# Splitting the last output-weight subtraction and reordering the last feed-forward batch in an attention kernel

**Profile.** One profiled execution on the slowest core, in us unless ns is written; L12 is line 12 of the kernel. 1 busy time (PEld: TensorE's weight loads), 2 busy tenths in 40 slices (PEclk: granted clock), 3 DMA queues, 4 the chain that ended last, 5 costly groups with the idle time before them and its releaser, 6 DMA issues.

```text
span 829.9 us, 12653 instructions
## 1 busy us (share of the span) xinstructions
PE 822.9 (99%) x4220; PEld 700.7 (84%) x4220; DVE 588.0 (71%) x974; ACT 386.4 (47%) x957; POOL 261.8 (32%) x239
## 2 busy tenths in 40 slices
PE   9999999999999999999999999999999999999998
PEld 7888888888888888888888888888888888888897
DVE  6865835845757787777677767776777677787663
ACT  5643643532552455844544454444444444463221
POOL 0000000000000002955555555555555555362121
PEclk9999999999999999999999999999999999999999
DMA  8446546748976447376666666666666655740011
GB/s 310 183 154 202 173 152 213 206 152 184 223 264 193 143 165 250 135 219 191 200 202 196 178 205 205 185 182 208 204 186 182 207 180 159 259 154 1 14 39 51
DMA packets 122144, 147.53 MB, mean 178 GB/s; under 512 B 12640, under 2 KB 77024, under 8 KB 121824
## 3 DMA queue, kind: packets, MB, share of 16 engines
q1 hardware_dynamic: 122080, 146.72, 57.6%
HBM read 96.34 MB, written 50.34 MB: 177 GB/s over the span
## 4 chain that ended last, share of the span: by engine, by line
PE 95%; DVE 1%; issue 1%; POOL 1%; ACT 1%; DMA 0%; SPq 0%; DVEq 0%; POOLq 0%
PE ps L1250 17%; PE ps L1252 17%; PE ps L1251 17%; PE ps L1391 7%; PE ps L1393 7%; PE ps L1392 7%; PE ps L1358 7%; PE ps L1303 6%; PE ps L1442 1%; PE ps L1440 1%; PE ps L1441 1%; PE ps L1480 1%; PE ps L1479 1%; PE ps L1478 1%; PE ps L1259 1%
## 5 line engine op out<-in xcount | busy, mean ns | idle before, releaser
L606 ACT ACTIVATE part<-ps 128x512 f32<-128x512 f32 x138 | 82.5, 598 | 296.1 <-PE ps L1252 296.1
L514 POOL TENSOR_TENSOR probs<-probs,row_scale 128x512 f32<-128x512 f32 x64 | 67.6, 1056 | 183.2 <-DVE row_scale L1108 183.0
L514 POOL TENSOR_TENSOR bias_mask<-room,mask_neg 128x512 f32<-128x512 f32 x64 | 74.5, 1164 | 123.3 <-DMA room<-bias 123.3
L1391 PE MATMUL ps<-wo_hi,at_hi 128*128 128x512 f32 x256 | 102.5, 400 | 0.3 <-DVE resid L1054 0.3
L754 ACT ACTIVATE probs<-probs,neg_max 128x128 f32<-128x128 f32 x256 | 99.2, 391 | 3.3 <-DVE neg_max L1095 3.3
L1393 PE MATMUL ps<-wo_hi,at_lo 128*128 128x512 f32 x256 | 100.2, 391 | 0.0
L1392 PE MATMUL ps<-wo_lo,at_hi 128*128 128x512 f32 x256 | 99.6, 389 | 0.0
L1054 DVE TENSOR_TENSOR resid<-ps,resid 128x512 f32<-128x512 f32 x128 | 85.0, 685 | 20.1 <-PE ps L1393 20.0
L1250 PE MATMUL ps<-wide_hi,kw_hi 128*128 128x512 f32 x224 | 96.6, 431 | 0.1
L1252 PE MATMUL ps<-wide_hi,kw_lo 128*128 128x512 f32 x224 | 87.9, 392 | 0.0
L1250 PE MATMUL ps<-wide_hi,c_hi 128*128 128x512 f32 x224 | 87.2, 389 | 0.3 <-DVE wide_lo L830 0.3
(11 more groups left out here) (133 smaller groups left out, 1698.4 us busy)
## 6 DMA issues: line engine op xcount, KB each, us to landing
k_room<-stage SPq DMA_DIRECT2D x64, 256.0 KB, 2.2
v_room<-stage SPq DMA_DIRECT2D x64, 256.0 KB, 2.5
room<-k_room SPq DMA_DIRECT2D x64, 256.0 KB, 2.8
room<-v_room SPq DMA_DIRECT2D x64, 256.0 KB, 3.8
kraw<-wqk SPq DMA_DIRECT2D x30, 512.0 KB, 5.1
turn_room<-blocks_t SPq DMA_DIRECT2D x224, 64.0 KB, 1.8
probs_t<-turn_room SPq DMA_DIRECT2D x56, 256.0 KB, 4.0
room<-wv SPq DMA_DIRECT2D x16, 512.0 KB, 6.0
```

Source lines behind the costliest of these rows:

```text
L514: return nc.gpsimd.tensor_tensor(o, a, b, op)
L606: return nc.scalar.activation(o, i, ACT.Copy)
L1391: pe.matmul(ps_o[i][:, :], ah, wh, start=(h == 0), stop=False)
```

**Starting point.**

| | before |
|---|---|
| time, median of 3 runs | 831.74 us (831.59 to 834.42) |
| profiled execution, its own time | 831.66 us |
| its span | 829.9 us |
| PE busy | 822.9 us (99%) |
| DVE busy | 588.0 us (71%) |
| ACT busy | 386.4 us (47%) |
| POOL busy | 261.8 us (32%) |
| granted PE clock | 1.0 |

**Reference program.**

```python
# attention, on hidden = layernorm(x):
x = _rmsnorm(hidden_states, ln_weight)
h_q = (x @ w_q.T).reshape(b, lq, H, DH)
h_k = (key_value_states @ w_k.T).reshape(b, lk, H, DH)
h_v = (key_value_states @ w_v.T).reshape(b, lk, H, DH)
score = jnp.einsum('bqhd,bkhd->bhqk', h_q, h_k) + position_bias[None]
score = jax.nn.softmax(jnp.where(m, score, -jnp.inf), axis=-1)
score = jnp.where(m, score, 0.0)
attn = jnp.einsum('bhqk,bkhd->bqhd', score, h_v).reshape(b, lq, H * DH)
y = hidden_states + attn @ w_out.T
# feed-forward, on layernorm(x + y):
result = jnp.einsum('bsi,oi->bso', x, W) + b
scores = jnp.einsum('bsed,bsed->bse', q, k) / math.sqrt(DK)
w = jax.nn.softmax(scores, axis=-1)
h = jnp.einsum('bsi,eri->bser', x, A)
combined = jnp.einsum('bse,bser,eor->bso', w, h, Bm)
out = (x + y) + result + combined
```

**Patch.** Five things are changed. The warm-up matmuls multiply a tile of zeros that DVE sets first, in place of the identity that POOL builds, and there are 9 in place of 8. V's last operand is rounded by ACT ahead of two evictions in unit 4. In the last head pair `wo_lo` is made in two halves (one head each) in blocks 2 and 3, behind `at_low`, in place of whole in block 2 ahead of `at_low`; one of the two additions of output block 58 moves ahead of the wait for the last exponentials. In the feed-forward layer the last batch's q, k and adapter products stand between the two halves of the W products of the batch before, with ACT's and DVE's orders to match. Two semaphores of one pair of transfers become one.

```diff
-WARM = 8
+WARM = 9
...
             for n in range(PLAIN, Q0 + 1):
+                m, ks = wide_steps(n)
+                if n == 4:
+                    wide_high(m, ks[0])
                 u3_copy(n)
                 if n < Q0:
                     t1_copy(n + 1)
-                m, ks = wide_steps(n)
-                for k in ks:
-                    wide_high(m, k)
+                if n != 4:
+                    for k in ks:
+                        wide_high(m, k)
                 c21_copy(n)
...
-            for b in range(B):
+            def first_parts_out(b):
                 act.wait_ge(fa_done, b + 1)
                 if b >= 2:
                     act.wait_ge(u_done, b - 1)
...
+            for b in range(B):
+                if b < B - 1:
+                    first_parts_out(b)
                 act.wait_ge(route_max, b + 1)
...
+                if b == B - 2:
+                    first_parts_out(B - 1)
                 act.wait_ge(ut_done, b + 1)
...
-                dve.wait_ge(stat_in, 16)
+                dve.wait_ge(stat_moved, 48)
...
+            nc.vector.memset(part_u3[:, 0:P], 0.0).then_inc(zeros_ready, 1)
             for i in range(4):
                 plain_low(i)
...
-            def wo_low(g):
+            def wo_low(g, heads=slice(0, 2)):
                 dve.wait_ge(wo_hi_done, g + 1)
                 if g >= 2:
                     dve.wait_ge(o_done, 2 * NB * (g - 1))
-                sub(wo_lo[:, g % 2].rearrange("p h n -> p (h n)"), wo_raw,
-                    wo_hi[:, g % 2].rearrange("p h n -> p (h n)")).then_inc(wo_lo_done, 1)
+                raw = wo_raw.rearrange("p (h n) -> p h n", h=2)
+                sub(wo_lo[:, g % 2, heads], raw[:, heads], wo_hi[:, g % 2, heads]).then_inc(wo_lo_done, 1)
...
-                if j == (3 if g < G - 1 else 2):
+                if j == 3 and g < G - 1:
                     wo_low(g)
...
                 if s >= LAG:
                     at_low(s - LAG)
+                if g == G - 1 and j >= 2:
+                    wo_low(g, slice(j - 2, j - 1))
+                if s == BLOCKS - 1:
+                    add_output(BLOCKS - 6, (0,))
                 dve.wait_ge(exp_done, s + 1)
...
-            add_output(BLOCKS - 6)
+            add_output(BLOCKS - 6, (1,))
...
-                else:
+                elif b < B - 1:
                     u_low(b - 1)
...
+                if b == B - 1:
+                    u_low(b - 1)
                 dve.wait_ge(route_exp, b + 1)
...
-            pe.wait_ge(consts_ready, 1)
+            pe.wait_ge(zeros_ready, 1)
             for i in range(WARM):
-                pe.matmul(ps[7][:, 0:P], ident[:, :], ident[:, :], start=True, stop=True)
+                pe.matmul(ps[7][:, 0:P], part_u3[:, 0:P], part_u3[:, 0:P], start=True, stop=True)
...
-                    pe.wait_ge(wo_lo_done, g + 1)
+
+                    pe.wait_ge(wo_lo_done, g + 1 if g < G - 1 else G + 1)
...
+            for b in range(B):
+                if b < B - 1:
+                    first_parts(b)
                 if b > 0:
                     pe.wait_ge(u_done, b)
...
                 for c in range(C):
+                    if b == B - 2 and c == C // 2:
+                        add_adapters(b - 1)
+                        first_parts(B - 1)
                     yh, yl = yt(b)[c]
...
-                if b > 0:
+                if b > 0 and b != B - 2:
                     add_adapters(b - 1)
```

More of the change, by code:

```diff
@@ L217, in build @@
         early_in, xt_in = sem("early_in"), sems("xt_in", 4)
-        stat_out, stat_in = sem("stat_out"), sem("stat_in")
+        stat_moved = sem("stat_moved")
         k_in_sem, v_in_sem = sems("k_in", 4), sems("v_in", 4)
@@ L223, in build @@
         stored = sem("stored")
+        zeros_ready = sem("zeros_ready")
         ident_zero, consts_ready, mask_ready = sem("ident_zero"), sem("consts_ready"), sem("mask_ready")
@@ L413, in _ @@
                         sp.dma_start(stat_room[0, B * P * i:B * P * (i + 1)].rearrange("(b p) -> p b", p=P),
-                                     t, allow_slow_non_contiguous=True).then_inc(stat_out, 16)
+                                     t, allow_slow_non_contiguous=True).then_inc(stat_moved, 16)
                 if n == 20:
-                    sp.wait_ge(stat_out, 32)
-                    sp.dma_start(room[:, 4096:6144], stat_room.to_broadcast([P, 2 * B * P])).then_inc(stat_in, 16)
+                    sp.wait_ge(stat_moved, 32)
+                    sp.dma_start(room[:, 4096:6144], stat_room.to_broadcast([P, 2 * B * P])).then_inc(stat_moved, 16)
                 if n in (22, 24):
@@ L1456, in _, with first_parts @@
             pe.wait_ge(fq_lo_done, 1)
-            for b in range(B):
+            def first_parts(b):
                 pe.wait_ge(yt_lo, b + 1)
```

**After the run.** The kernel needs nearly the same time, 0.24% less.

| | before | after |
|---|---|---|
| time, median of 16 runs each | 831.59 us | 829.59 us |
| lowest to highest | 830.12 to 834.42 us | 828.08 to 830.82 us |
| ratio after / before, 95% interval | | 0.9976 (0.9970 to 0.9982) |
| profiled execution: time, span | 831.66, 829.9 us | 829.91, 828.1 us |
| PE busy | 822.9 us | 822.5 us |

What follows compares the result with a forecast made beforehand. The prediction took TensorE to bound the kernel, busy 822.9 of 829.9 us. From 831.7 us it took 1.5 us (1.2 and 0.3), with perhaps 0.2 us coming back: 830.4 us, range 829.4 to 832.0.

Steps and rivals of the forecast that it cites:

- The main cause: Last head pair: at_lo first, wo_lo in halves and one early resid addition remove TensorE's two waits, gaining 1.2 us.
- The term of 1.2 us: Last head pair: the listed TensorE waits of 0.9 us for at_lo and 0.3 us for resid both go.
- V's last operand, 0.3 us: ScalarE's queue: moving V's last operand ahead of two evictions removes TensorE's 0.3 us wait for wide_lo.
- 0.2 us of loss into the feed-forward part: Feed-forward part: perhaps 0.2 us of the 1.5 us gain comes back as small waits.
- The earlier warm-up, nothing: Start: no gain, since matmuls around 10.2 us wait for an operand ScalarE converts until 10.08 us.
- The last feed-forward batch, nothing: Last batch's early products: more time for the router, but its transpose had no listed wait; the 0.4 us copy wait stays.
- The counter-case: Last head pair: both wo_lo halves meet GpSimd's work, early addition delays last probabilities; TensorE waits 1.5 us more, 832.5 us.

**Why the prediction was right.**

The prediction was 830.4 us with a range of 829.4 to 832.0 us, and the time is 829.59 us, in the range near its low end. The gain forecast was 1.3 us and the gain measured is 2.0 us (1.5 to 2.5 us). The main cause is the last head pair: GpSimd held up VectorE's subtraction for `wo_lo`, TensorE waited behind it in two places, and the new order freed 1.6 us of TensorE's time there.

**The main cause, right in mechanism, too small in size.** This step said that the whole subtraction for `wo_lo`, run by VectorE ahead of the one for `at_lo` in the last head pair, makes TensorE wait twice, and that the new order takes both waits away for 1.2 us. That is where the time came from. With this part of the change alone the kernel was 1.8 us faster (ratio 0.9978, 0.9969 to 0.9987), and TensorE's matmuls gained 1.63 us in that pair. With this part taken out of the full change the ratio to the kernel before was 0.9994 (0.9984 to 1.0003).

The term of 1.2 us was mis-sized: it measured 1.64 us in the trace, since I had summed the idle times that the profile lists. A matmul of 512 columns is shown as busy for 0.39 us, while the next one in a stream starts 0.23 us behind it. So 0.16 us of a shown matmul overlaps its successor. The first matmul behind a wait has its successor start 0.31 us and not 0.23 us behind it. Behind V's last operand, with 0.27 us listed in the kernel before, this can be read from TensorE's timeline (start us, duration us):

```profile
57.73 0.39 PE L1252 MATMUL ps<-wide_hi,c_lo 128*128 128x512 f32 x1
58.38 0.47 PE L1250 MATMUL ps<-wide_hi,c_hi 128*128 128x512 f32 x1 [0.27 <-DVE wide_lo L830]
58.69 0.40 PE L1251 MATMUL ps<-wide_lo,c_hi 128*128 128x512 f32 x1
```

From 57.73 to 58.69 us are 0.96 us for two steps that take 0.46 us in the changed kernel (57.49 to 57.95 us). The stall is 0.50 us, not 0.27 us. These are the two waits of the last pair in the kernel before:

```profile
744.07 1.13 PE L1358 MATMUL ps<-probs_t,room 128*128 128x128 f32 x8 [0.92 <-DVE at_lo L830]
749.57 0.47 PE L1391 MATMUL ps<-wo_hi,at_hi 128*128 128x512 f32 x1 [0.26 <-DVE resid L1054]
```

0.92 and 0.26 us were listed. TensorE's lead grew by 1.16 us at the first and by 0.50 us at the second.

**Why `wo_lo` took 3.04 us.** The prediction took this duration as it stood. It is not the operation's own. Timeline of GpSimd in the kernel before:

```profile
739.84 2.40 POOL L514 TENSOR_TENSOR wide_lo<-kraw,wide_hi 128x1024 fp32r<-128x1024 f32 x1
```

It ran until 742.24 us, and `wo_lo` ended 1.08 us behind it. With GpSimd's subtraction moved one block later, and VectorE's order left as it was, `wo_lo` took 1.22 us, the wait for `at_lo` vanished, that for `resid` shrank, and the kernel was 1.3 us faster (ratio 0.9984, 0.9974 to 0.9993). With the whole `wo_lo` moved behind `at_lo`, it took 1.89 us and again ended 1.08 us behind GpSimd's. The first half in the changed kernel took 1.35 us and ended 0.55 us behind it, and the second half, free of GpSimd, took 0.68 us. In every case what remains behind GpSimd's end is about 0.1 us less than the time of the operation alone. The other head pairs of the kernel before show the same: in 14 of the 15 a GpSimd operation was running when `wo_lo` began, it took 1.49 us once and 1.98 to 2.00 us otherwise, and each time it ended 1.08 us behind GpSimd's; in the one where GpSimd was free it took 1.18 us. No wait of TensorE is listed behind those. The Trainium skill, "SBUF — State Buffer", section "SBUF: two separate sides", says that the port pair that VectorE and GpSimd share is an exclusive lock, taken by whichever starts first for its whole instruction, and that a VectorE operation with two SBUF inputs takes part in it against a GpSimd operation that reads SBUF. The trace agrees: `at_lo`, which reads one of its inputs from PSUM, took its usual 0.69 us during the same GpSimd subtraction in the changed kernel.

**Order or width.** The prediction gave its 1.2 us to order, halves and early addition together. With the order changed and `wo_lo` kept whole, only 0.6 us of the 1.6 us came; the time was 0.9994 (0.9985 to 1.0004) of before. The reciprocal and the additions to `resid` stood behind it, and TensorE waited for them in two places, with 0.3 us listed and about 0.5 us lost at each. The first, at 744.20 us, lies ahead of the early addition and so belongs to the halves. Which of halving and the early addition takes away the second stays open.

**V's last operand, 0.3 us: mechanism right, and the trace shows 0.5 us there.** The wait is gone. How much of it reaches the end is open. Ahead of the first product with probabilities that are turned through memory, at about 355 us, TensorE waited 0.3 us before and 0.9 us after, and 0.6 us of a lead of 0.74 us went there. The prediction had no such step; it had put 0.2 us of loss into the feed-forward part, where the lead fell by 0.05 us. The view of waits names no releaser, but the landing of the transfer that brings the turned probabilities settles it: it landed at 354.80 us before and at 354.65 us after, and in all seven kernels traced here the product starts 0.09 to 0.10 us behind that landing. The transfer was issued 0.41 us earlier after the change (349.79 against 350.20 us) and took longer (4.86 against 4.60 us). It took 4.36 to 4.86 us in the seven, so the wait is not fixed by the change: with no difference up to that point, the kernel with GpSimd's subtraction moved alone waited 0.8 us there. The start and V's operand together, alone, measured 0.9992 (0.9983 to 1.0001), which does not separate nothing from 1 us.

**The earlier warm-up, nothing: not contradicted, but not shown, and the reason given does not hold.** The step said that TensorE waits around 10.2 us for an operand converted until 10.08 us, and that neither the loads nor that conversion move. In the kernel before, TensorE has no listed wait there; its two matmuls at 10.23 us took 0.53 us start to start in place of 0.46 us, so the late operand cost at most 0.07 us. And the conversion does move: it began at 9.45 us before and at 8.47 us after, and between 8.06 and 9.45 us in the seven kernels. What the step had in mind happened once: in the kernel with the start and V's operand alone, TensorE was 0.28 us ahead at 7.24 us, waited 0.23 us for a converted operand at 8.98 us, and was 0.07 us behind at 12 us. The warm-up began at 1.05 us and not at 1.52 us, and the first real matmul started at 4.91 us against 4.96 us. TensorE's lead at 12 us was 0.23, -0.07 and 1.11 us in the three executions with the earlier warm-up, and 0.03, -0.20 and -0.35 us in three that have the start of the kernel before. The trace's record of the full clock (2.4 GHz) began at 5.07 to 6.92 us in the three and at 7.04 to 7.37 us in the four with the start of the kernel before. One traced execution of each kernel does not tell an effect of nothing from one of half a microsecond.

**The last feed-forward batch, nothing: borne out by the trace.** The lead is 1.79 us at 749.57 us and 1.74 us at the last matmul. The last batch's weighted adapters are ready earlier: VectorE ended them 1.87 us ahead of their transpose (821.53 against 823.40 us), where it was 0.18 us before (824.95 against 825.13 us). Since the transpose waited for nothing in either kernel, this only adds slack. The 0.37 us behind the transpose stayed to the hundredth. This part was not run alone.

**The counter-case did not come.** The strongest way to the other side, 832.5 us, had each half of `wo_lo` meet GpSimd's work and the early addition hold back the last probabilities for 1.5 us. Only the first half met it, and it ended 0.66 us earlier than the whole one had. The figure of 832.5 us is not a sum of its terms either: 1.5 us on top of 830.4 us would be 831.9 us.

**What to carry to other kernels.**

When an operation of VectorE takes clearly longer than the same form elsewhere (here 3.04 us against 1.18 us), look at what GpSimd runs beside it before you shorten or move the operation itself. Here moving GpSimd's 2.40 us subtraction one block later, two lines, gave 1.3 us, most of what the reordering of VectorE gave (1.8 us; by the traces 1.5 against 1.6 us). A stall of a pipelined TensorE is priced by the distance between starts on both sides of it and not by the listed idle time, which left out 0.23 us of 0.50 us.

**What was not expected of the hardware.**

The moment at which matmuls go from about half to full rate at the start differs between executions of kernels whose start is the same. The changed kernel and the one with its last pair put back both begin the warm-up at 1.05 us. TensorE's timeline of the first:

```profile
4.91 1.20 PE L1289 MATMUL ps<-c_hi,kw_hi 128*128 128x512 f32 x2
5.91 1.05 PE L1292 MATMUL ps<-c_hi,kw_lo 128*128 128x512 f32 x2
6.76 0.70 PE L1295 MATMUL ps<-c_lo,kw_hi 128*128 128x512 f32 x2
```

and of the second:

```profile
4.94 0.76 PE L1285 MATMUL ps<-c_hi,kw_hi 128*128 128x512 f32 x2
5.54 0.63 PE L1288 MATMUL ps<-c_hi,kw_lo 128*128 128x512 f32 x2
6.01 0.62 PE L1291 MATMUL ps<-c_lo,kw_hi 128*128 128x512 f32 x2
```

Two matmuls of 512 columns take 1.00 us start to start from 4.91 us in one and 0.60 us from 4.94 us in the other, and the next two 0.85 and 0.47 us; later both take 0.46 us. The profile's figure for the granted clock is 1.00 in these stretches in both, but it stands at 1.00 also for time for which the trace has no clock record. The record of the full clock (2.4 GHz) begins at 6.92 us in the first kernel and at 5.07 us in the second, which is where the spacing changes. The second kernel was 1.1 us ahead of the kernel before at 12 us. Its fourth operand was also converted earlier, at 8.06 us against 8.47 us in the changed kernel.

VectorE also holds up GpSimd. In the kernel before, GpSimd's scaling of the probabilities took 1.95 us and not 1.04 us where VectorE was in a subtraction with two SBUF inputs when it began. Timeline of GpSimd:

```profile
736.79 1.95 POOL L514 TENSOR_TENSOR probs<-probs,row_scale 128x512 f32<-128x512 f32 x1 [0.46 <-DVE row_scale L1108]
...
744.28 1.04 POOL L514 TENSOR_TENSOR probs<-probs,row_scale 128x512 f32<-128x512 f32 x1 [2.05 <-DVE row_scale L1108]
```

and of VectorE:

```profile
736.63 1.22 DVE L830 TENSOR_TENSOR wide_lo<-ksum,wide_hi 128x1024 fp32r<-128x1024 f32 x1
```

VectorE's subtraction ended at 737.85 us, and GpSimd's operation ended 0.89 us later.
